# Second layer's context and layer norm moved one batch ahead; all first-layer tiles normalised before the splits

## The diff under test

- VectorE normalises the tiles of chunks 2 to 5 in one go, ahead of the splits of k and q. On TensorE all of the second chunk's down projection and the q projection of chunk 2 come before the score steps instead of between them. The q stores of chunk 5 are issued ahead of the first row maxima' load and of the score loads of the second pair.
- The context projections of batch 1 are put into the last pair of the attention loop, and VectorE makes sums and deviations of batch 1 before the second layer starts. Within batch b it makes those of b+2, at the end of its list.
- ScalarE normalises batch b+1 before the gates of batch b, and takes its transposes after three of the six blocks.
- TensorE's order within a batch: second down projection of the batch before, pair sums ahead of the gates, transposes between the gates, context of b+2 among and behind the gates, first down projection last. The reciprocal (`invert`) is its own step on VectorE.
- GpSimd writes the normalised context in place.

```diff
             load_ctx(PAIRS - 1)
             load_cn(2)
             store_ctx_n(PAIRS - 1)
+            load_cn(3)
             for b in range(B):
-                store(b, 0)
-                if b == 0:
-                    load_cn(3)
-                store(b, 1)
+                for tc in range(2):
+                    store(b, tc)
             for tc in range(2):
                 sp.wait_ge(out_stored[tc], 16 * B)
 
...
                                          scale=rstd[:, t:t + 1]).then_inc(xn1_ready, 1)
 
             def take_xnT1(b):
-                if b == 1:
-                    act.wait_ge(ctx_n_ready, PAIRS)
                 for n in range(2):
                     act.wait_ge(x1_turned, 2 * b + n + 1)
                     nc.scalar.copy(xnT1(b, n), ps[:, 3 - n, :]).then_inc(xnT1_ready, 1)
...
                 for tc in range(2):
                     heads(b, tc)
                 load_table(ACT.Silu)
+                if not is_last(b):
+                    normalise1(b + 1)
                 for at in range(2 * BLK):
-                    if at == BLK and not is_last(b):
-                        normalise1(b + 1)
-                    if at == 2 * BLK - 1 and not is_last(b):
+                    silu_and_up(1, 2 * BLK * b + at, at, silu1, up1)
+                    if at == BLK - 1 and not is_last(b):
                         take_xnT1(b + 1)
-                    silu_and_up(1, 2 * BLK * b + at, at, silu1, up1)
                 if not is_last(b):
                     load_table(ACT.Sigmoid)
             batches(mix)
...
             late = slice(TPC * XN_LATE, NT)
             nc.vector.scalar_tensor_tensor(out=nmr[:, late], in0=mv[:, late, 0], scalar=-1.0, in1=rstd[:, late],
                                            op0=ALU.mult, op1=ALU.mult).then_inc(nmr_ready, 1)
-            for c in range(EARLY, 2 * EARLY):
+            for c in range(EARLY, XN_LATE):
                 normalise0(c)
             for step in range(4):
                 split_k(dve, 0, step)
             for c in range(EARLY):
                 for step in range(4):
                     split_q(dve, c, step)
-            for c in range(2 * EARLY, XN_LATE):
-                normalise0(c)
 
             dve.wait_ge(v_ones, 3)
             for h in range(2):
...
                                                    in1=k[:, tc, :], op0=ALU.add, op1=ALU.mult
                                                    ).then_inc(kv_ready, 1)
 
-            def last_den():
-
-                c = 2 * B - 1
-                dve.wait_ge(scans, 3 * c + 1)
-                dve.wait_ge(den_done, c)
-                nc.vector.tensor_tensor(p3[:, 1, :], s_q[:, 1, :], c_k[:, 1, :], ALU.mult).then_inc(den_step, 1)
-
             def running_sums(b, tc):
                 c = 2 * b + tc
                 dve.wait_ge(kv_ready, 2 * c + 2)
...
                     start = 0.0 if tc == 0 else dst[:, 0, CH - 1:CH]
                     nc.vector.tensor_tensor_scan(dst[:, tc, :], ps[:, ONES_BANK, :], k[:, tc, :], start,
                                                  ALU.mult, ALU.add).then_inc(scans, 1)
-                    if n == 0 and c == 2 * B - 1:
-                        last_den()
-
-            def divide(b, tc):
+
+            def invert(b, tc):
                 c = 2 * b + tc
                 dve.wait_ge(den_done, c + 1)
                 nc.vector.reciprocal(p4[:, tc, :], ps[:, DEN_BANK, :]).then_inc(rden_ready, 1)
+
+            def divide(b, tc):
+                c = 2 * b + tc
                 dve.wait_ge(num_step, 3 * c + 3)
                 wait(dve, y_done[1], c - 1)
                 dve.wait_ge(rden_ready, c + 1)
...
             statistics(0)
             normalise(0)
             first_input()
-            invert_sums(PAIRS - 1)
+            for n in range(2):
+                add_proj(1, n)
+            statistics(1)
+            normalise(1)
 
             dve.wait_ge(exp_done, 4 * UNITS * GROUPS)
             nc.vector.memset(ps[:, ONES_BANK, :], 1.0).then_inc(ones_ready, 1)
             dve.wait_ge(ones_ready, 1)
+            invert_sums(PAIRS - 1)
 
             def mix(b):
                 if not is_first(b):
-                    divide(b - 1, 1)
-                if not is_last(b):
-                    add_proj(b + 1, 0)
+                    add_y1(0, b - 1)
                 products(b, 0)
                 running_sums(b, 0)
                 if not is_first(b):
-                    add_y1(0, b - 1)
+                    add_y1(1, b - 1)
                 products(b, 1)
-                if not is_last(b):
-                    add_proj(b + 1, 1)
-                    statistics(b + 1)
-                    normalise(b + 1)
                 running_sums(b, 1)
+                invert(b, 0)
                 divide(b, 0)
-                if not is_first(b):
-                    add_y1(1, b - 1)
+                invert(b, 1)
+                if b + 2 < B:
+                    add_proj(b + 2, 0)
+                divide(b, 1)
+                if b + 2 < B:
+                    add_proj(b + 2, 1)
+                    statistics(b + 2)
+                    normalise(b + 2)
             batches(mix)
-            divide(B - 1, 1)
             for tc in range(2):
                 add_y1(tc, B - 1)
 
...
 
             def piece0(m):
 
-                if m < NC - EARLY:
-                    c = m + EARLY
+                if m < NC - EARLY - 1:
+                    c = m + EARLY + 1
                     if c in (3, 4):
                         pe.wait_ge(v_all_ready, 4 * (c - 2))
                     wait(pe, q_f32, c - 2 if c > 4 else 0)
                     project_q(c)
                     return
-                m -= NC - EARLY
-                if m < TPC - 2:
-                    down0(1, 2 + m)
-                    return
-                m -= TPC - 2
+                m -= NC - EARLY - 1
                 c, r = divmod(m, 2 * BLK + TPC)
                 c += SPLIT_FROM
                 if r < 2 * BLK:
...
             pe.wait_ge(xnT_ready, NC)
             pe.wait_ge(kvT_ready[0], 2)
             project_kv(1)
-            for t in range(2):
+            for t in range(TPC):
                 down0(1, t)
             turn_v()
+            project_q(EARLY)
 
             def project_ctx(b, n):
 
...
                     else:
                         for t in range(2, TPC):
                             down0(NC - 1, t)
-                    if is_last_pair(i) and g in (PROJECT_AT, PROJECT_AT + 2):
-                        project_ctx(0, (g - PROJECT_AT) // 2)
+                    for b in range(2):
+                        at = PROJECT_AT[b]
+                        if is_last_pair(i) and g in (at, at + 2):
+                            project_ctx(b, (g - at) // 2)
                     if is_last_pair(i) and g == TURN_AT:
                         for n in range(2):
                             turn_xn1(0, n)
...
 
                 c = 2 * b + tc
                 pe.wait_ge(h_ready[1], BLK * (c + 1))
+                if c == 0:
+                    pe.wait_ge(ctx_taken, UNITS)
                 wait(pe, x_added[1], c)
                 for n in range(TPC):
                     for k in range(BLK):
...
 
                 query(b, 0)
                 value(b, 0)
-                if not is_last(b):
-                    project_ctx(b + 1, 0)
                 key(b, 0)
                 query(b, 1)
                 key(b, 1)
-                if is_first(b):
-                    pe.wait_ge(ctx_taken, UNITS)
-                else:
-                    project(b - 1, 0)
-                value(b, 1)
-                if not is_last(b):
-                    project_ctx(b + 1, 1)
-                pe.wait_ge(sig_ready, 8 * b + 6)
-                gates_and_ups(b, 0)
-                pair_sums(b, 0)
                 if not is_first(b):
                     project(b - 1, 1)
-                gates_and_ups(b, 1, range(TPC))
-                if is_last(b):
-                    pair_sums(b, 1)
-                else:
+                value(b, 1)
+                pe.wait_ge(sig_ready, 8 * b + 6)
+                pair_sums(b, 0)
+                gates_and_ups(b, 0)
+                if not is_last(b):
                     for n in range(2):
                         turn_xn1(b + 1, n)
+                gates_and_ups(b, 1, range(TPC))
+                if b + 2 < B:
+                    project_ctx(b + 2, 0)
                 gates_and_ups(b, 1, range(TPC, 2 * BLK))
-                if not is_last(b):
-                    pair_sums(b, 1)
+                pair_sums(b, 1)
+                if b + 2 < B:
+                    project_ctx(b + 2, 1)
+                project(b, 0)
             batches(mix)
-            for tc in range(2):
-                project(B - 1, tc)
+            project(B - 1, 1)
 
 
 A_LOADS, B_LOADS = 16 * 4, 16 * 4
...
 EARLY = 2
 SPLIT_FROM, SPLIT_AT = 3, 4
 XN_LATE, WARM_UP = 6, 28
-PIECES = NC - EARLY + TPC - 2 + (2 * BLK + TPC) * (NC - SPLIT_FROM)
+STORED_FIRST = 6
```

(36 more changed lines are left out.)

## The program it belongs to

```python
xn = layernorm(x)
x = x + L0_attn(xn) + L0_ffn(xn)   # 16 heads of 8, one shared k and v head, full softmax
xn = layernorm(x)
x = x + L1_attn(xn) + L1_ffn(xn)   # 64 heads of 2, causal linear attention
# ffn, both layers
h = silu(xn @ wg.T) * (xn @ wu.T); return h @ wd.T          # hidden 384, int weights / 127
# L1 attention: q, k softmaxed over the 2 channels of a head
kv = cumsum(k[..., None] * v[..., None, :]); kn = cumsum(k)
out = (q @ kv) / sum(q * kn); return out @ Wo.T + bo
```

## The kernel as it stood

| | |
|---|---|
| time, median of 3 (lowest to highest) | 858.79 us (858.39 to 860.05) |
| profiled execution: time / span | 861.19 us / 859.3 us |
| busy: TensorE / VectorE / ScalarE / GpSimd | 95% / 87% / 80% / 21% |
| mean granted TensorE clock | 0.98 |
| span up to 100 us | first phase and first score steps |
| span from about 727 us | second layer, TensorE busy 93% of 760 to 820 us |

### Profiler output for the unedited kernel

How to read it: one execution, slowest core, us unless ns; L and a number is a source line. 1 busy time by engine, 2 the same in 40 slices (tenths; PEclk the granted TensorE clock), 3 DMA queues, 4 the chain that set the end, 5 groups by cost and what they waited for, 6 DMA issues and landing times.

```text
span 859.3 us, 17620 instructions
## 1 busy us (share of the span) xinstructions
PE 814.4 (95%) x7076; PEld 282.9 (33%) x7076; DVE 750.4 (87%) x886; ACT 690.3 (80%) x1266; POOL 178.0 (21%) x166
## 2 busy tenths in 40 slices
PE   8799979999999999999999999999999999599997
PEld 6344433222222222222222222222222323255555
DVE  7948758999999999999999999999999550978986
ACT  4544428999999999999999999999999889465572
POOL 3515641000010010001001000100100120557675
PEclk9979989999999999999999999999999999989999
DMA  4273020122121232212124121223302110201001
GB/s 138 77 146 73 26 74 25 26 62 61 27 73 38 51 79 54 52 28 72 37 56 88 41 51 35 66 52 58 88 3 50 50 53 15 63 1 49 13 26 38
DMA packets 35963, 45.41 MB, mean 53 GB/s; under 512 B 12516, under 2 KB 25060, under 8 KB 34344
## 3 DMA queue, kind: packets, MB, share of 16 engines
q1 hardware_dynamic: 35016, 42.50, 21.4%
q10 hardware_dynamic: 864, 1.77, 0.7%
HBM read 26.15 MB, written 13.63 MB: 46 GB/s over the span
## 4 chain that ended last, share of the span: by engine, by line
PE 79%; DVE 10%; ACT 5%; issue 2%; SPq 1%; POOL 1%; DMA 1%; DVEq 0%; ACTq 0%; POOLq 0%
PE ps L1317 33%; PE ps L1303 30%; PE ps L1146 5%; PE ps L1281 4%; ACT probs L826 4%; PE ps L1158 2%; PE ps L1409 1%; ACT qa L793 1%; PE ps L1135 1%; DVE arena L1055 1%; DVE probs L903 1%; DVE rstd L877 1%; DVE tmp L872 1%; DVE arena L1074 1%; DVE stats L888 1%
## 5 line engine op out<-in xcount | busy, mean ns | idle before, releaser
L958 DVE TENSOR_REDUCE negmax<-ps 128x1 f32<-128x1024 f32 x512 | 584.6, 1214 | 27.0 <-PE ps L1281 26.9
L826 ACT ACTIVATE probs<-ps 128x512 f32<-128x512 f32 x1024 | 549.1, 595 | 31.8 <-PE ps L1303 10.1
L1317 PE MATMUL ps<-probs,v_st 128*32 128x256 f32 x4096 | 327.0, 391 | 10.4 <-ACT probs L826 10.2
L1303 PE MATMUL ps<-qb,kb 50*128 50x512 bf16 x1024 | 310.7, 381 | 0.2
L1281 PE MATMUL ps<-ka,qa 48*128 48x512 bf16 x980 | 300.3, 382 | 0.4 <-DVE negmax L958 0.4
L1317 PEld LDWEIGHTS ps<-probs,v_st 128*32 128x32 f32 x4096 | 80.7, 108 | 225.0 <-ACT probs L826 215.6
L1303 PEld LDWEIGHTS ps<-qb,kb 50*128 50x128 bf16 x1024 | 63.3, 93 | 212.2 <-ACT probs L826 201.2
L1146 PE MATMUL ps<-xnT,wT 128*128 128x512 f32 x192 | 98.3, 638 | 16.7 <-ACT arena L716 16.6
L329 POOL CAST nm_parts<-nm_turned 128x32 bf16<-128x32 f32 x15 | 3.6, 240 | 428.2 <-DVE nm_turned L966 428.2
L617 POOL TENSOR_TENSOR arena<-arena 128x512 f32<-128x512 f32 x48 | 62.0, 1300 | 60.0 <-ACT arena L718 59.7
L1281 PEld LDWEIGHTS ps<-ka,qa 48*128 48x128 bf16 x980 | 57.9, 93 | 26.4 <-issue 13.8
(11 more groups left out here) (110 smaller groups left out, 461.9 us busy)
## 6 DMA issues: line engine op xcount, KB each, us to landing
qa<-q_near SPq DMA_DIRECT2D x16, 256.0 KB, 4.1
qb<-q_near SPq DMA_DIRECT2D x16, 256.0 KB, 4.3
v_st<-arena SPq DMA_DIRECT2D x16, 256.0 KB, 4.0
c_scr<-ctx_raw SPq DMA_DIRECT2D x16, 256.0 KB, 2.0
xres<-_attn_hidden_states_dram SPq DMA_DIRECT2D x8, 256.0 KB, 7.1
q_near<-arena SPq DMA_DIRECT2D x32, 64.0 KB
q_far<-arena SPq DMA_DIRECT2D x32, 64.0 KB
qa<-q_far SPq DMA_DIRECT2D x16, 128.0 KB, 4.1
```

What stands on the lines that cost most here:

```text
L826: nc.scalar.activation(probs[:, g % 2, k, :], ps[:, b_bank(g, k), :], ACT.Exp).then_inc(exp_done, 1)
L958: nc.vector.tensor_reduce(negmax[:, par, h, tt:tt + 1], ps[:, slot:slot + 2, :], AX.XY, ALU.max, negate=True).then_inc(max_taken, 1)
L1303: nc.tensor.matmul(ps[:, b_bank(g, k), :], kb[rows, par, kt * P:(kt + 1) * P], qb[rows, par, 4 * slot + k, :], start=True, stop=True).then ...
L1317: last = nc.tensor.matmul(ps[32 * q:32 * q + 32, 7, cols], v_st[:, par, kt, slot, :], probs[:, g % 2, q, cols], start=(u_g == 0 and half = ...
```

## A guess before measuring

The prediction took TensorE to limit the phase behind the start, with the long attention loop merely shifted. From 858.8 us it subtracted 3.8 for the start and 3 for the second layer, giving 852 us, range 845 to 858.

## On the chip

New time over old: 1.0023, so close to no change.

The changed kernel took 861.26 us (median of 12 runs, 860.68 to 864.23) against 859.24 us (858.28 to 861.22): a ratio of 1.0023, with a 95% interval of 1.0013 to 1.0032. The spans of the two profiled executions differ less, 859.5 against 859.3 us, because the profiled execution of before, with 861.19 us, lies 1.95 us above the median of its runs.

A forecast was written before the change was run, and what follows sets the result against it.

The forecast's parts named there:

- I count 5.90 - 2.14, about 3.8 us: At the start: TensorE's 5.90 us idle before its transposes goes, first score loads come 2.14 us later; about 3.8 us gained.
- strongest way to the other side: First loads eat the start's gain; second layer's two 4 us waits bring slow matmuls, 11.8 against 11: about 861 us; slower 0.10.
- Gaps of about 11 us give way to about 8 us, so about 3 us remain: Second layer, TensorE: about 11 us of gaps replaced by waits of some 4 us in batches 0 and 1; 3 us gained.
- the old gaps: Second layer, TensorE before the change: 4.57 us before the gates with slow matmuls 1.9, about 2.1 in each of two later batches.

## Afterwards

### Why the prediction was wrong

The forecast was 852 us, 7 us faster; the change made the kernel 0.23% slower, 861.26 against 859.24 us. The main cause is in the second layer: TensorE waits twice 4.09 us for an add that VectorE issues behind a reciprocal of 3.36 us, and runs slowly after each wait. With that add alone moved ahead of the reciprocal the changed kernel took 852.41 us, 1.10% or 9.4 us less. By the ratios the change adds up like this:

| part | share of the time | us |
|---|---|---|
| q stores of chunk 5 issued sooner | -0.77% | -6.6 |
| the rest of the start | +0.34% | +2.9 |
| last pair and second layer | +0.66% | +5.7 |
| all | +0.23% | +2.0 |

From the intervals of the ratios, each part is good to about 2 us; this is an estimate.

1. *"I count 5.90 - 2.14, about 3.8 us"*, for the tiles normalised ahead of the splits. This step failed, in its sign: the tiles ahead of the splits cost time instead of saving 3.8 us. With the tiles put back behind the splits the changed kernel took 858.14 us, 3.4 us less. The loads of the first scores were taken to come 2.14 us later, the time of eight tiles. They were issued 5.0 us later, at 45.34 against 40.36 us: the splits of the first q chunk began 2.0 us later (34.85 against 32.82 us) and took 2.9 us longer (6.3 us, to 41.12, against 3.3 us, to 36.16). TensorE then waited 5.14 and 1.96 us for them, 7.1 us in place of 5.90, and the first score steps ran slowly. The prediction had named this as its strongest way to the other side, and still put the gain into the sum. First and last split of that chunk and the first score load, before and then after:

```profile
32.82 0.41 DVE L346 CAST arena<-arena 128x512 bf16<-128x512 f32 x1
...
35.47 0.69 DVE L351 TENSOR_TENSOR arena<-arena 128x512 bf16<-128x512 f32 x1
...
40.36 0.64 SPq L411 DMA_DIRECT2D qa<-q_near  x1
```

```profile
34.85 1.48 DVE L346 CAST arena<-arena 128x512 bf16<-128x512 f32 x1
...
39.47 1.65 DVE L351 TENSOR_TENSOR arena<-arena 128x512 bf16<-128x512 f32 x1
...
45.34 0.64 SPq L411 DMA_DIRECT2D qa<-q_near  x1
```

2. *No term for the stores.* The edit that gains most had none. With the stores of chunk 5 alone moved ahead of the loads, the kernel before took 853.55 us, 6.6 us less, because a store behind a waiting load kept ScalarE from a buffer for 7.45 us and TensorE from its gates for 5.10 us. So the start as a whole came out at -3.7 us, almost the 3.8 of the forecast, by luck: the reason is one that the forecast did not contain.

3. *"Gaps of about 11 us give way to about 8 us, so about 3 us remain"*, for TensorE in the second layer. This step failed: instead of some 3 us falling away, the waits alone rose from 15.7 to 17.3 us. The size of the new waits was right (4 us each was said, 4.09 measured). The difference was mis-sized on both sides. The slow matmuls behind a gap were counted for the old gaps and not for the new ones; those ran 2.05 us instead of 1.05, and 3.44 and 3.54 instead of 2.84, together 3.3 us for the two batches. And the gaps taken away were fewer: all other waits of TensorE in the second layer fell from 15.7 to 9.1 us, 6.6 us, because its first batch kept waits of 2.15, 1.57 and 1.74 us. Slow matmuls stayed there too: 12 gates and ups took 7.51 us, against 5.63 later. New waits with their slow matmuls, 11.5 us, stand against that.

4. *The last pair* had no term, as if it were free. The context projections of batch 1 took 1.16 us each there (1.05 and 1.91 us in the second layer before). They came into a stretch in which TensorE is the limit: the lead of 3.7 us at the transposes of batch 0 is 1.5 us at the last context. From the first product with v to the copy of the last context the loop took 592.8 to 592.9 us in the three profiled executions with these projections, and 590.6 to 590.7 in the three without: the last pair costs 2.2 us. The second layer has the projections no more, so that most of this is a shift and not a loss by the rows.

How the 9.4 us of the swapped add divide, the profiled executions show. From the copy of the last context to the end they took 134.96 us with the change and 125.56 with the add moved as well. TensorE's busy time fell from 113.84 to 109.78 us for the same 472 matmuls, its idle time from 21.1 to 15.8, and the granted clock rose from 0.95 to 0.99. So about 5.3 us are waiting and 4.1 us slow matmuls.

What stays open is how much the second layer itself lost. The same stretch took 132.28, 133.28 and 135.30 us in three executions of its old program, so the 134.47 and 134.96 us in two executions of the new one do not settle it. TensorE's new order at the start was not run alone.

### What to carry to other kernels

When work moves one stage ahead, look on every in-order engine whether what the next engine waits for now stands behind a long instruction of that engine's list; one swap of two VectorE instructions was worth 9.4 us here, more than the forecast for the whole rearrangement. Look along the DMA queue for a store whose data is ready but which stands behind a load that waits: that cost 6.6 us here and showed on ScalarE only as a wait for a "DMA". When a gap on TensorE is weighed against another, count the slow matmuls after it on both sides.

### What the runs showed of the hardware

- **Slow matmuls after a gap vary from run to run.** After the idle 5.90 us and 16 transposes (3.99 and 4.00 us), the same 16 matmuls (the k and v projection) took 3.64 us in the profiled run of before, and 1.92 us in the run with the stores alone moved, whose program is the same up to there; with the 12 matmuls behind them (1.60 against 2.21 us) that is the whole lead of 2.1 us at the first score step, 51.59 against 53.71 us. The two rows, of before and of that run:

```profile
47.12 3.64 PE L1166 MATMUL ps<-xnT,wT 128*32 128x512 f32 x16 [0.68 <-ACT xnT L722]
```

```profile
47.33 1.92 PE L1166 MATMUL ps<-xnT,wT 128*32 128x512 f32 x16 [0.68 <-ACT xnT L722]
```

  The factor fits the two levels of TensorE's clock, 1.2 and 2.4 GHz; the granted clock of 40 to 60 us was 0.74 in the run of before and 0.84 in the other. The Trainium skill, "TensorE: Matmul & The Clock Gate", section "What's actually happening", says that the lower clock is the default and that activity releases it; the trace agrees in so far as slow matmuls are found behind the idle time, 3.64 us for what took 1.92 in the other run. That the moment of release differs between runs by this much may be a part of the spread of the kernel before, 858.28 to 861.22 us; this was not tested. Larger spreads occur: the changed kernel and the one with the add moved, the same program up to there, reached the first product with v at 131.68 and 134.62 us.

- **VectorE's elementwise steps take a multiple of their time beside GpSimd's.** In the changed kernel, timeline of VectorE and GpSimd:

```profile
36.37 1.65 DVE L351 TENSOR_TENSOR arena<-arena 128x512 f32<-128x512 f32 x1
38.05 1.38 DVE L346 CAST arena<-arena 128x512 bf16<-128x512 f32 x1
...
41.23 0.43 DVE L346 CAST arena<-arena 128x512 bf16<-128x512 f32 x1
41.69 0.69 DVE L351 TENSOR_TENSOR arena<-arena 128x512 f32<-128x512 f32 x1
```

```profile
33.99 5.17 POOL L617 TENSOR_TENSOR arena<-arena 128x512 f32<-128x512 f32 x3 [4.75 <-ACT arena L716]
39.11 1.46 POOL L588 TENSOR_TENSOR xres<-xres,arena 128x512 f32<-128x512 f32 x1
```

  While GpSimd multiplies and adds (33.99 to 40.57 us), the subtraction takes 1.65 us and the cast 1.38; after it 0.69 and 0.43. The later start of the splits moved those of the first q chunk wholly into that stretch, and this is how a start 2.0 us later became loads 5.0 us later. The Trainium skill, "SBUF — State Buffer", section "Who interferes with whom", says that a VectorE instruction with two SBUF inputs, or a cast in a mode with two ports, and a GpSimd instruction that reads SBUF exclude each other for a whole instruction; the trace agrees, with these numbers, though no row shows in which mode the cast ran. A small step suffered most. In the kernel before, one step of the second layer's deviations (128x8, two inputs in SBUF) took 3.42 us beside GpSimd's products, and the next two 1.19 us each; the others of the kind take 0.17:

```profile
742.49 2.35 POOL L639 TENSOR_TENSOR xnT<-xnT 64x1024 f32<-64x1024 f32 x1 [0.97 <-DMA xnT<-r_scr]
742.67 3.42 DVE L877 SCALAR_TENSOR_TENSOR rstd<-tmp,rstd 128x8 f32<-128x8 f32 x1
```

  These steps lie on the chain that ends in the old gap of 4.57 us ahead of the gates, and are 5.3 us longer than three of 0.17. What the gap would have been without GpSimd's products was not tested.
